# A gather, interaction and MLP kernel: z2 matmuls, x1 copies and split pieces at other places in the order, and three fp32 matmuls ahead of the first tile

### What is the reference?

```python
e = stack([tbl_f[ids[:, f]] for f in range(39)], axis=1)       # (512, 39, 16) fp32
x1 = einsum('bid,bjd,ijh->bhd', e, e,  W0.reshape(39, 39, 128))
x2 = einsum('bid,bjd,ijh->bhd', e, x1, W1.reshape(39, 128, 128))
z = sum(concatenate([x1, x2], axis=1), axis=-1)                # (512, 256)
h = concatenate([z, dense_ctx], axis=1)                        # (512, 272)
h = maximum(h @ W_top1 + b_top1, 0)                            # -> 512
h = maximum(h @ W_top2 + b_top2, 0)                            # -> 256
y = h @ W_top3                                                 # (512, 1)
```

### What does the change do?

From tile 1 on, 22 of the 39 matmuls of `make_z2` of the tile before are issued ahead of the slots: 12 ahead of the turns of stage 0, 5 between the turns and the first pair sums, 5 behind these. The other 17 go in slots 0 to 5, three at a time, where the kernel before has five at a time in slots 0 to 7. `copy_z`, the hidden layers and `make_y` come one or two slots earlier. On ACT the three copies of x1 in slots 18, 20 and 22 are issued ahead of the squares of their slot. On DVE the splits and the parts for `make_g` are issued in single pieces over more slots, with the same operations. Ahead of tile 0, PE runs three fp32 matmuls of 512 columns on constants, once the first 20 gathers have landed; nothing reads their result. The first 20 gathers therefore signal a semaphore of their own.

```diff
--- before.py
+++ after.py
@@ -74,6 +74,9 @@
 
 
 SPLITS = 10
+WARM_AT, WARM = 20, 3
+
+Z2_TURN, Z2_SUM, Z2_SLOT = 12, 17, 22
 
 
 def build(nc, tables, ids, dense_t, w0_pairs, w1, wt1, bt1, wt2, bt2, wt3,
@@ -142,6 +145,7 @@
         mlp_in = sem("mlp_in")
         pad_clear = sem("pad_clear")
         rows0 = [sem(f"rows0_{t}") for t in range(TILES)]
+        rows_warm = sem("rows_warm")
         rows1 = [sem(f"rows1_{t}") for t in range(TILES)]
         rows2 = [sem(f"rows2_{t}") for t in range(TILES)]
         edges_set = sem("edges_set")
@@ -243,6 +247,8 @@
             for t in range(TILES):
                 for f in range(M):
                     rows = rows0[t] if f < F0 else rows1[t] if f < F1 else rows2[t]
+                    if t == 0 and f < WARM_AT:
+                        rows = rows_warm
                     pool.indirect_dma_start(
                         out=emb[:, t, f * D:(f + 1) * D], out_offset=None, in_=tables[f],
                         in_offset=bass.IndirectOffsetOnAxis(ap=idx[:, t * M + f:t * M + f + 1], axis=0),
@@ -309,15 +315,13 @@
                         read_late(t, 2)
                     if s == 11:
                         read_late(t, 3)
+                    if s in (18, 20, 22):
+                        copy_xk(b + (s - 18) // 2)
                     if s + AHEAD < SLOTS:
                         square(first + s + AHEAD)
-                    if s == 18:
-                        copy_xk(b)
                     if s == 20:
                         turned_hi(b)
-                        copy_xk(b + 1)
                     if s == 22:
-                        copy_xk(b + 2)
                         turned_hi(b + 1)
                         copy_g(b, 1)
                 copy_g(b, 3)
@@ -362,62 +366,77 @@
             nc.vector.tensor_copy(w0_hi[AT2:P, CHUNKS, :], w0_lo[AT2:P, CHUNKS, :].bitcast(F32)).then_inc(w0_ready, 1)
             nc.vector.memset(xdiag[:, :, :, :].bitcast(F32), 0.0).then_inc(edges_set, 1)
 
-            def split_stage0(t):
+            def split_stage0(t, i):
                 done = SPLITS * t
                 e = emb_u[:, t, :, :, :]
-                dve.wait_ge(rows0[t], 16 * N0)
...
+                if i == 0:
+                    dve.wait_ge(rows0[t], 16 * (N0 if t > 0 else N0 - WARM_AT))
+                    if t == 0:
+                        dve.wait_ge(rows_warm, 16 * WARM_AT)
+                        dve.wait_ge(edges_set, 1)
...
-            def split_stage1(t):
+            def split_stage1(t, i):
...
+                if i == 0:
...
+                    nc.vector.tensor_copy(split1_q[:, :, :, lo:lo + NPR].bitcast(F32R), prod_q).then_inc(split_step, 1)
+                if i == 1:
+                    dve.wait_ge(rows1[t], 16 * N1)
...
+                if i == 2:
...
-            def split_stage2(t):
+            def split_stage2(t, i):
...
+                if i == 0:
...
+                if i == 1:
+                    dve.wait_ge(rows2[t], 16 * N2)
...
+                if i == 2:
...
-            def parts_for_g(t, f, g, done):
+            def parts_for_g(t, i):
+                f, g = ((0, F1), (F1, M))[i // 2]
                 e = emb_v[:, t, :, f:g]
-                if t > 0:
-                    dve.wait_ge(spilled, 16 * t)
-                nc.vector.tensor_copy(gparts[:, :, 0, f:g].bitcast(F32R), e).then_inc(parts_step, 1)
-                dve.wait_ge(parts_step, 4 * t + done + 1)
-                nc.vector.tensor_tensor(gparts[:, :, 1, f:g], e, gparts[:, :, 0, f:g], ALU.subtract).then_inc(parts_step, 1)
+                if i % 2 == 0:
+                    if t > 0:
+                        dve.wait_ge(spilled, 16 * t)
+                    nc.vector.tensor_copy(gparts[:, :, 0, f:g].bitcast(F32R), e).then_inc(parts_step, 1)
+                else:
+                    dve.wait_ge(parts_step, 4 * t + i)
+                    nc.vector.tensor_tensor(gparts[:, :, 1, f:g], e, gparts[:, :, 0, f:g],
+                                            ALU.subtract).then_inc(parts_step, 1)
 
             def read_stage0(t, i):
                 q = turn_entry(t, i)
@@ -479,7 +498,8 @@
                 dve.wait_ge(y_ready, t + 1)
                 nc.vector.tensor_copy(yrow[:, bass.ts(t, P)], y_bank[0:1, 0:P]).then_inc(y_copied, 1)
 
-            split_stage0(0)
+            for i in range(4):
+                split_stage0(0, i)
             read_stage0(0, 0)
             read_stage0(0, 1)
             for t in range(TILES):
@@ -488,15 +508,19 @@
                 for s in range(SLOTS):
                     if s + 1 < SLOTS:
                         low(first + s + 1)
+                    if s == 2:
+                        split_stage1(t, 0)
                     if s == 4:
-                        split_stage1(t)
+                        split_stage1(t, 1)
+                        split_stage1(t, 2)
                     if s == 5:
                         read_late(t, 2)
-                    if s == 8:
-                        parts_for_g(t, 0, F1, 0)
-                    if s == 10:
-                        split_stage2(t)
-                        parts_for_g(t, F1, M, 2)
+                    if s in (6, 7):
+                        parts_for_g(t, s - 6)
+                    if s in (8, 9, 10):
+                        split_stage2(t, s - 8)
+                    if s in (12, 13):
+                        parts_for_g(t, s - 10)
                     if s == 11:
                         read_late(t, 3)
                     if s == 20:
@@ -505,13 +529,13 @@
                         if s == 0:
                             dve.wait_ge(mlp_in, 7 * 16)
                     else:
-                        if s == 8:
+                        if s == 6:
                             copy_z(t - 1)
-                        if s == 12:
+                        if s == 10:
                             relu1(t - 1)
-                        if s == 14:
+                        if s == 13:
                             relu2(t - 1)
-                        if s == 16:
+                        if s == 15:
                             copy_y(t - 1)
                     if s == 22:
                         turned_lo(b + 1)
@@ -525,7 +549,8 @@
                     copy_g(b + n, 0)
                     copy_g(b + n, 2)
                 if t + 1 < TILES:
-                    split_stage0(t + 1)
+                    for i in range(4):
+                        split_stage0(t + 1, i)
                     read_stage0(t + 1, 0)
                     read_stage0(t + 1, 1)
             copy_z(TILES - 1)
@@ -667,12 +692,22 @@
             pe.wait_ge(edges_set, 2)
             pe.wait_ge(sel_cast, 1)
             pe.wait_ge(w0_ready, 3)
+
+            pe.wait_ge(rows_warm, 16 * WARM_AT)
+            for _ in range(WARM):
+                nc.tensor.matmul(pair[:, 1, :], ident[:, :], stage[:, 0:COLS], start=True, stop=True)
             for t in range(TILES):
                 first, b = SLOTS * t, BLOCKS * t
+                if t > 0:
+                    make_z2(t - 1, 0, Z2_TURN)
                 turn_stage0(t, 0)
                 turn_stage0(t, 1)
+                if t > 0:
+                    make_z2(t - 1, Z2_TURN, Z2_SUM)
                 pair_sums(first)
                 pair_sums(first + 1)
+                if t > 0:
+                    make_z2(t - 1, Z2_SUM, Z2_SLOT)
                 for s in range(SLOTS):
                     if s + AHEAD < SLOTS:
                         pair_sums(first + s + AHEAD)
@@ -693,14 +728,14 @@
                         make_g(b, 3)
                     layer1(first + s)
                     if t > 0:
-                        if s < 8:
-                            make_z2(t - 1, 5 * s, min(5 * s + 5, M))
-                        if s in (10, 11):
-                            hidden1(t - 1, 2 * s - 20)
-                            hidden1(t - 1, 2 * s - 19)
-                        if s in (13, 14):
-                            hidden2(t - 1, s - 13)
-                        if s == 16:
+                        if s < 6:
+                            make_z2(t - 1, Z2_SLOT + 3 * s, min(Z2_SLOT + 3 * s + 3, M))
+                        if s in (8, 9):
+                            hidden1(t - 1, 2 * s - 16)
+                            hidden1(t - 1, 2 * s - 15)
+                        if s in (12, 13):
+                            hidden2(t - 1, s - 12)
+                        if s == 15:
                             make_y(t - 1)
                 make_g(b + 1, 0)
                 make_g(b + 1, 1)
```

More of the change, by code:

```diff
@@ L384, in split_stage1 @@
-            def split_stage1(t):
+                if i == 0:
[4 more added lines that the diff above has]
+                    else:
+                        dve.wait_ge(ring_full, turn_entry(t - 1, 1) + 1)
+                    nc.vector.tensor_copy(split0_u[:, :, :, 0:N0].bitcast(F32R), e[:, :, :, 0:N0]).then_inc(split_step, 1)
@@ new lines, in split_stage0 @@
+                if i == 1:
+                    if t > 0:
```

(57 more changed lines are left out.)

### Where does the old version spend its time?

How to read it: one execution, slowest core, us unless ns; L and a number is a source line. 1 busy time by engine, 2 the same in 40 slices (tenths; PEclk the granted TensorE clock), 3 DMA queues, 4 the chain that set the end, 5 groups by cost and what they waited for, 6 DMA issues and landing times. The chain is left out here.

```text
span 281.4 us, 3592 instructions
## 1 busy us (share of the span) xinstructions
PE 215.7 (77%) x1220; PEld 181.2 (64%) x1220; DVE 156.1 (55%) x281; ACT 144.9 (52%) x281; POOL 159.5 (57%) x162
## 2 busy tenths in 40 slices
PE   0300078769795899999877999998949999979994
PEld 0300056547595798776775987867939878759893
DVE  7567245594566254965574357655653568556102
ACT  1000056678863546677645465776554575685100
POOL 5777777777777777777777777777750000000000
PEclk9999999797999699999997999999998999999999
DMA  6770000035000000280010000730000003500000
GB/s 238 273 265 7 6 7 6 7 100 103 6 6 7 8 6 7 89 112 7 8 9 6 6 8 6 168 33 7 6 5 3 1 0 115 74 0 2 0 2 0
DMA packets 16595, 12.11 MB, mean 43 GB/s; under 512 B 11873, under 2 KB 15265, under 8 KB 16450
## 3 DMA queue, kind: packets, MB, share of 16 engines
q1 hardware_dynamic: 11154, 9.92, 13.4%
q0 software_dynamic: 4992, 1.29, 5.3%
q10 hardware_dynamic: 432, 0.68, 0.7%
HBM read 9.25 MB, written 2.62 MB: 42 GB/s over the span
## 5 line engine op out<-in xcount | busy, mean ns | idle before, releaser
L246 POOL DMA_INDIRECT emb<-in_tbl,idx x156 | 158.3, 1015 | 48.7 <-issue 47.2
L443 DVE TENSOR_TENSOR sq_lo<-squares,sq_hi 128x512 fp32r<-128x512 f32 x96 | 65.8, 689 | 59.8 <-ACT sq_hi L281 40.9
L278 ACT ACTIVATE squares<-ring 128x512 f32<-128x512 f32 x96 | 58.1, 606 | 43.7 <-PE ring L584 43.5
L281 ACT ACTIVATE sq_hi<-ring 128x512 fp32r<-128x512 f32 x96 | 58.0, 604 | 0.0
L584 PE MATMUL ring<-xt,sel 96*128 96x512 f32 (+1 forms) x96 | 45.0, 476 | 13.7 <-ACT sq_hi L281 9.7
L636 PEld LDWEIGHTS pair<-gs,w_sb 128*128 128x128 f32 x312 | 41.8, 205 | 3.2 <-issue 0.8
L636 PE MATMUL pair<-gs,w_sb 128*128 128x128 f32 x312 | 41.9, 288 | 0.6 <-ACT gs L298 0.6
L600 PE MATMUL acc<-sq_lo,w_hi 128*128 128x512 f32 x96 | 40.6, 423 | 1.4 <-DVE sq_lo L443 1.4
L597 PE MATMUL acc<-sq_hi,w_hi 128*128 128x512 f32 x96 | 41.6, 433 | 0.0
L598 PE MATMUL acc<-sq_hi,w_lo 128*128 128x512 f32 x96 | 40.2, 419 | 0.0
L584 PEld LDWEIGHTS ring<-xt,sel 96*128 96x128 f32 (+1 forms) x96 | 19.7, 209 | 21.8 <-ACT sq_hi L281 10.0
(11 more groups left out here) (75 smaller groups left out, 288.8 us busy)
## 6 DMA issues: line engine op xcount, KB each, us to landing
spill<-gparts SPq DMA_DIRECT2D x4, 640.0 KB, 2.9
xdiag<-spill SPq DMA_DIRECT2D x32, 80.0 KB, 3.3
emb<-in_tbl,idx POOLq DMA_INDIRECT x156, 2.4
w_sb<-in_w SPq DMA_DIRECT2D x1, 2496.0 KB, 9.4
wt_sb<-in_wt SPq DMA_DIRECT2D x2, 512.0 KB, 10.4
gs<-in_w_pairs SPq DMA_DIRECT2D x2, 448.0 KB, 5.5
gs<-in_sel ACTq DMA_DIRECT2D x1, 384.0 KB, 5.1
gs<-in_inc ACTq DMA_DIRECT2D x1, 213.0 KB, 6.3
```

The lines of the kernel that those rows point to most:

```text
L246: pool.indirect_dma_start(out=emb[:, t, f * D:(f + 1) * D], out_offset=None, in_=tables[f], in_offset=bass.IndirectOffsetOnAxis(ap=idx[:, ...
L278: nc.scalar.activation(squares[:, g % NP, :], ring[:, q % RING, :], ACT.Square).then_inc(squared, 1)
L281: nc.scalar.activation(sq_hi[:, g % NS, :], ring[:, q % RING, :], ACT.Square).then_inc(sum_read, 1)
L443: nc.vector.tensor_tensor(sq_lo[:, g % NS, :], squares[:, g % NP, :], sq_hi[:, g % NS, :].bitcast(F32), ALU.subtract).then_inc(lo_ready, 1)
```

### What were the times without the change?

| | |
|---|---|
| time, median of 3 | 282.84 us (282.11 to 283.65) |
| time of the profiled execution | 283.19 us |
| its span | 281.4 us |
| mean granted TensorE clock | 0.964 |
| PE busy | 215.7 us (77%) |
| DVE busy | 156.1 us (55%) |
| ACT busy | 144.9 us (52%) |
| GpSimd busy | 159.5 us (57%) |

### What did the forecast say?

PE was taken to set the pace of the first eight slots from tile 1 on, idling between tiles. Boundaries 12.6, x1 copies 3 and early matmuls 1.4 sum to 17 us, so 266 us, between 260 and 273.

### What happened to the run time?

The edit saved 5.1% of the run time.

The changed kernel took 268.93 us (median of 4 runs, 267.93 to 270.25) against 283.25 us (median of 4 runs, 282.11 to 285.05): a ratio of 0.9492, 95% interval 0.9425 to 0.9558. That is 14.3 us faster, inside the range of 260 to 273, and 2.7 us less than the 17 us of the forecast. The profiled execution has a span of 266.9 us, 14.5 us less, and a mean granted clock of 0.968.

The account below looks back on a forecast made before the run.

Parts of the forecast that it names:

- The boundary: 12.6 us forecast: Between tiles, from tile 1 on: moving 22 z2 matmuls out of the slots gains 4.2 us per boundary, 12.6 us in all.
- 4.8 us per boundary for the moved work: First eight slots of later tiles: 44 records fewer at an estimated 0.11 us each, 4.8 us per boundary, at three boundaries.
- 1.7 us for the clock: At each boundary: PE stays busy, so the clock should not fall to 1.2 GHz, about 1.7 us.
- 1.3 us for later turns: Ahead of the turns: twelve moved matmuls, 2.6 us, stand in a gap of 1.3 us, so turns start some 1.3 us later.
- 1.0 us for slots that another engine limits: Lightened slots: 1.0 us per boundary taken off for slots that ScalarE or DVE now limits.
- The x1 copies: 3 us forecast: PE's waits for x1 copies, 6.2 us: earlier copies remove them, but only 3 us is counted.
- ScalarE is nearly full there: At the x1 copies: ScalarE has little room, so 3 us is counted of PE's 6.2 us of waits.
- The three matmuls ahead of tile 0: 1.4 us forecast: In PE's idle time before tile 0's split: the clock rises for the turns and after, about 1.4 us gained.
- the clock would fall back only in part: Tile 0, after the turns: the raised clock partly falls again in the casts, leaving about 1.4 us gained.

### Why was the prediction right in the whole and off in its terms?

The kernel went from 283.25 to 268.93 us. The main cause is that 22 of the 39 second-layer (z2) matmuls of each earlier tile left slots in which PE set the pace and went into its idle time between two tiles. With this move alone the kernel took 272.5 us, a ratio of 0.9596, of the whole change's 0.9492.

1. **The boundary: 12.6 us forecast, 13.2 us found.** The prediction took 4.8 us per boundary for the moved work and 1.7 us for the clock, and off them 1.3 us for later turns and 1.0 us for slots that another engine limits. In tile 3 of the traces, slots 0 to 7 went from 18.98 to 13.30 us, and the stretch ahead of slot 0 from 5.52 to 6.93 us: 4.3 us net; 4.7 us in tile 1, where the clock before was low for twice as long. How this splits was measured with 22 matmuls of no use in the same gaps and z2 left in the slots. That kernel took 281.9 us, a ratio of 0.9946: in tile 3 its clock stayed high and gave 1.4 us back in slots 0 to 7, and slot 0 started 1.4 us later. So clock and delay cancel but for 0.7 us in tile 1, and the gain is the moved work: 17.57 us with all z2 in the slots at the high clock against 13.30 us. The moved work gave 4.3 us for the 4.8 priced, the clock 1.4 for 1.7 (tile 1: 1.65), and the delay cost 1.4 for 1.3; the 0.5 us that the moved work lacks is half of what was taken off for other engines. Slot 5 gained nothing. It takes 3.0 us with five z2 matmuls, with three, or with none as in tile 0, because the turn of stage 1, its casts and two squares stand in one chain there.

2. **What the prediction left out: the earlier MLP costs about 3 us.** It had no term for the hidden layers, which moved too. Slot 11 has the same kind of chain as slot 5, for the turn of stage 2, and takes 2.9 us whether matmuls of the hidden layer stand in it or not. Before, half of the first hidden layer ran in that stall for nothing. In slots 8 and 9 it has nothing to hide behind: they went from 0.93 us each to 2.27 us, while slot 10 shrank from 3.35 to 1.81 us, and slots 8 to 11 together grew by 1.15 us per later tile. With the MLP alone put back the kernel took 264.69 us, a ratio of 0.9351 (0.9288 to 0.9414) against 0.9425 to 0.9558 for the whole change. Its later tiles were 1.1 us shorter each (0.8 us in tile 1), apart from a stretch of low clock (point 6). This is the largest term that the forecast lacked: with the MLP put back the gain was 18.5 us, for the 17 forecast.

3. **The split pieces: not priced, about 2 us.** The sum held 1.0 us per boundary for slots that ScalarE or DVE limits, but nothing for what the single pieces save. With z2 moved alone slots 8 to 11 took 9.10 us, since DVE put 2.1 us of other work between two subtractions that PE needs; with the pieces 8.23 us, and the period 54.13 us against 54.83. The medians of the two kernels, 272.5 and 270.37 us, are as far apart as that; their ratios to the kernel before, 0.9596 and 0.9571, are only 0.7 us apart and don't decide it. The pieces also make the last part for `make_g` later, so in tile 0 the DMA that starts behind it (to `spill`, from which `xdiag`, `make_g`'s embeddings, is filled) was issued at 64.05 us and not at 60.16. In the changed kernel `xdiag` was there just before PE needed it. With the MLP put back PE waited 2.08 us for that transfer, which made slot 21 of tile 0 1.5 us longer.

4. **The x1 copies: 3 us forecast, 4.6 us found in the changed kernel.** The prediction halved PE's 6.2 us of waits because ScalarE is nearly full there. That reading was wrong: in slots 18 to 22 of tile 3 ScalarE was busy for 7.03 of 9.70 us, and the slots went from 9.7 to 8.5 us in every tile. Alone, the copies gave 2.7 us (280.73 us, ratio 0.9918, 0.9873 to 0.9963). In its trace 1.1 us of the 4.6 were lost in tile 0, whose gathers ended later, and 0.8 us at the boundaries: the idle time between the tiles is still there, and the clock was low for about twice as long in two of them and half as long in the third; with the gaps filled it stays high. Whether that is chance or follows from the shorter tiles is open.

5. **The three matmuls ahead of tile 0: 1.4 us forecast, no gain shown.** Without them the kernel took 269.43 us, which can't be told from 268.93. They made the turns take 1.09 us and not 1.94, and slot 0 started 0.64 us sooner; but the clock was at 0.50 again from 40 to 45.5 us, and when slot 21 started only 0.09 us was left. Tile 0 ended 0.93 us sooner, but for the rest of that PE waited, in the kernel without them, for the transfer of point 3. The failed step is that the clock would fall back only in part: slots 0 to 2 ran as slowly as without them. The Trainium skill, "TensorE: Matmul & The Clock Gate", section "What's actually happening", says that the throttled state is the default and that activity releases it; the turns at the high clock behind the three matmuls agree.

6. **Unpriced: a stretch of low clock.** From 168.9 to 172.1 us, behind the stall of slot 11 in tile 2, PE was granted the low clock in the profiled execution, and slot 12 took 3.36 us and not 1.83. The other two later tiles, and the kernel without the three matmuls, have the same stall and not the stretch. What decides it was not found.

Together, the two traces: 13.25 us for the three boundaries, 4.65 us for the copies in four tiles and 1.3 us for the rest of tile 0 (not assigned), less 3.4 us for slots 8 to 11 and 1.4 us in slots 12 to 17, which is the low clock. That is the 14.4 us between the spans. What the pieces save is inside: without them slots 8 to 11 would have lost more. That 14.3 us came so near to 17 is in part luck: the boundaries and copies gave 2.3 us more than forecast, and the two terms without a price, the slots 8 to 11 and the low clock, took 4.8 us.

### What carries over to other kernels?

Look for work whose producer is done before an idle stretch and that now stands where its engine sets the pace, and ask of the slots it leaves as well as of those it enters which chain sets their length: here the matmuls in the slot with a fixed stall cost nothing, and the same matmuls in a slot at PE's pace cost their full time. Before a group of matmuls is moved earlier, read what idle time they stand in. A busier PE kept its clock across these gaps, but where that delayed the next step by as much, only the work that was really gone from elsewhere counted. And when work of an engine that isn't the bottleneck is spread over more slots, look for the transfer that starts behind its last piece.

### What did the runs show of the hardware?

- In the kernel before, the clock fell across the boundary although no single wait of PE there was longer than 1.81 us. Its waits were 1.81, 1.05 and 0.75 us, between short groups, and the granted clock from 87.43 to 95.00 us was 0.68. In the changed kernel, whose PE waits 0.71 us once and then works nearly without a break, it was 1.00.
- Three fp32 matmuls of 512 columns took 5.46 us in six records, 0.91 us each. That is the low clock, as ten records of 128 columns took 2.33 us at it, or 0.23 us each, and 1.27 us at the high one. The next matmuls were fast, and those from 39.55 us on slow again, after waits of 1.05 and 0.94 us.
- In one series the kernel before took 284.11 us at a mean clock of 0.903, 285.12 us at 0.958 and 281.65 us at 0.969: the mean clock of an execution says little of its time. One reason shows at the start of two traces: of the kernel without the three matmuls, and of the one with z2 and the pieces moved.

```profile
40.00:44.60 4.60, 4.41 (x10) 3.47 (x11) 2.76 (x5) 3.36 (x8) 3.52 (x4) 1.00 0.06 7
```

```profile
40.00:43.80 3.80, 3.46 (x8) 2.79 (x9) 2.08 (x3) 3.18 (x7) 2.89 (x4) 0.50 0.11 8
```

  The matmuls of 512 columns take 0.63 us in both, as they do at the low clock, but the first trace gives a clock of 1.00. The trace of the changed kernel gives 1.00 for its three slow matmuls, too. So a 9 for the clock there is no proof of the high clock, and a mean of 0.987 and one of 0.936 can stand for the same matmuls.
